# A spectral filter with attention: the prologue's work divided anew among the engines, and products of ones on TensorE

### Which function is being tuned?

```python
def _forward(x, q, sigmas, center_shift, gamma, beta):
    qfft = fft(q)[:, None, :];  xfft = fft(x)
    s = pad(x.sum(axis=1), 'edge')                 # sum over channels, for every batch
    for i in range(8):
        g = gaussian_kernel1d(sigmas[i, 0], center_shift[i, 0])      # 15 taps
        vfft = fft(broadcast(conv(s, g)))
        mx = mean(vfft); my = mean(qfft)           # over all batches
        cov = (vfft - mx) * (qfft - my)
        a = sum((vfft - mx) ** 2); b = sum((qfft - mx) ** 2)
        w = 1.0 - exp(-abs(cov / (a * b + 0.001)) * 0.1)
        outs.append(abs(ifft(qfft * (1.0 - w) + xfft * w)) + x)
    o = stack(outs, axis=2)                        # then batch norm over (batch, channel, filter)
    scores = einsum('bl,bckl->bck', q, o);  return einsum('bck,bckl->bcl', softmax(scores), o)
# layer 1: RMS norms, FiLM by q, self-attention, cross-attention to fside, gate, FFN
```

### Which lines change?

- GpSimd leaves the prologue: all half-sums, `edge_pdf`, `row_mask`, `taps_n` and `Qm` are made by VectorE, `Qsq` by ScalarE; all of `Fw` of group 0 is made by VectorE.
- `LATE` goes from 6 to 8; the late half-sums come as single-batch operations that also accumulate, which replaces the separate sums of x.
- The query is loaded alone, first on ScalarE's queue, and is turned before the widths and rows are needed; rows and mask change their queues; `w_min` is loaded ahead of the film tables.
- The folds into `w_min` and the squares of `src` go to ScalarE: the folds before the square root of the weights, the squares into group 0 and behind the last group.
- TensorE runs eight products of a tile of ones, 4, 1, 1 and 2 of them, up to the first spectrum. Masks and film products are placed anew.
- ScalarE takes all spectra out.

```diff
-LATE = 6
+LATE = 8
-layer_early = [(n_sq[:], ...), (n_s[:], ...), (w_min[:], tiles(d["mha_in_wT"]))]
+layer_early = [(w_min[:], tiles(d["mha_in_wT"])), (n_sq[:], ...), (n_s[:], ...)]
 # SyncE
+                sp.dma_start(row_space[0:B], d["t_rows"]).then_inc(rows_in, 16)
-                for loads, done in ((film_tables, film_in), (layer_early, early_in), (layer_src, src_in),
+                for loads, done in ((layer_early, early_in), (film_tables, film_in), (layer_src, src_in),
 # GpSimd
+                nc.gpsimd.memset(warm[:], 1.0).then_inc(consts, 1)
-                for n in range(EARLY_PAIRS, PAIRS):
-                    pool.wait_ge(x_in[x_group(2 * n + 1)], 16)
-                    for par, op in enumerate((ALU.add, ALU.subtract)):
-                        nc.gpsimd.tensor_tensor(D[:, 2 * n:2 * n + 2, par, :], XT[:, 2 * n:2 * n + 2, 0, :],
-                                                XT[:, 2 * n:2 * n + 2, 1, :], op).then_inc(late_half_ok, 1)
 # ScalarE
+                act.dma_start(q16[:], d["cond"]).then_inc(q_in, 16)
-                for n in range(EARLY_PAIRS + 1):
+                for n in range(PAIRS - 1):
                     spectrum_out(n)
                 nc.scalar.activation(unused[:, 1:2], one[:], ACT.Sqrt)
+                act.wait_ge(early_in, 16 * len(layer_early))
+                for i in range(3 * NT):
+                    kt, part = divmod(i, 3)
+                    norm_w = n_s if part else n_sq
+                    nc.scalar.activation(w_min[:, kt, part * L:(part + 1) * L], w_min[:, kt, part * L:(part + 1) * L],
+                                         ACT.Copy, scale=norm_w[:, kt:kt + 1]).then_inc(fold_ok, 1)
                 act.wait_ge(*ready("prod"))
...
                 odd_half(0)
+                source_squares(0, dead_square)
...
+                source_squares(1, od[:, 0, 0:NT * L].rearrange("p (t l) -> p t l", t=NT))
 # TensorE
+                def keep_busy(times):
+                    for i in range(times):
+                        nc.tensor.matmul(spectrum_bank(0, 0)[:, 0:L], warm[:, 0:P], warm[:], start=True, stop=True)
+                pe.wait_ge(consts, 3)
+                keep_busy(4)
                 pe.wait_ge(head_in, 16)
+                pe.wait_ge(q_in, 16)
                 # transposes of q16
+                keep_busy(1)
                 # Q
+                keep_busy(1)
                 # widths, rows
+                keep_busy(2)
                 spectrum(0)
 # VectorE
+                    else:
+                        for b in (2 * n, 2 * n + 1):
+                            i = b - 2 * EARLY_PAIRS
+                            for par, sign in enumerate((1.0, -1.0)):
+                                v = nc.vector.scalar_tensor_tensor(out=D[:, b, par, :], in0=XT[:, b, 1, :], scalar=sign,
+                                                                   in1=XT[:, b, 0, :], op0=ALU.mult, op1=ALU.add,
+                                                                   accum_out=late_pm[:, par, i:i + 1])
-                for n in range(4, EARLY_PAIRS):
+                for n in range(3, PAIRS - 1):
                     sum_and_difference(n)
-                for b in range(B - LATE, B, 2):
-                    v = late_sums(b, b + 2)
-                    if 0 <= n - FOLD0 < 3 * NT:
-                        fold_norm(n - FOLD0)
-                    if 0 <= n - (SQUARES0 - OWN * NT + 1) < OWN * NT:
-                        source_squares(n - (SQUARES0 - OWN * NT + 1))
```

More of the change, by code:

```diff
@@ L210, in build @@
         rs_ok = [sem(f"rs_ok{i}") for i in range(4)]
-        layer_early = [(n_sq[:], d["sq_norm_w"]), (n_s[:], d["s_norm_w"]), (w_min[:], tiles(d["mha_in_wT"]))]
+        layer_early = [(w_min[:], tiles(d["mha_in_wT"])), (n_sq[:], d["sq_norm_w"]), (n_s[:], d["s_norm_w"])]
         layer_src = [(src[b][:], tiles(d["fside"][b])) for b in range(OWN)]
@@ L349, in build @@
             x_in = [sem1(f"x_in{i}") for i in range(len(X_ENDS))]
-            consts, step, pool_step = sem1("consts"), sem1("step"), sem1("pool_step")
+            consts, step = sem1("consts"), sem1("step")
             made_ps, done_dve = sem1("made_ps"), sem1("done_dve")
[L352 to L355, removed]
+            half_ok = sem1("half_ok")
+            D_ps, D_sb = sem1("D_ps"), sem1("D_sb")
+            z_ok, pdf_ok, Qsq_ok = (sem1(n) for n in ("z_ok", "pdf_ok", "Qsq_ok"))
             root_ok, th_ok = sem1("root_ok"), sem1("th_ok")
@@ L366, in build @@
             turn_ps, turn_act, turn_dve = sem1("turn_ps"), sem1("turn_act"), sem1("turn_dve")
-            small_tables = [(q16[:], d["cond"]), (widths[:, 0:P], d["sigmas"].rearrange("p o -> o p")),
+            small_tables = [(widths[:, 0:P], d["sigmas"].rearrange("p o -> o p")),
                             (widths[:, P:2 * P], d["centers"].rearrange("p o -> o p"))]
@@ L374, in build @@
             PAIRS = B // 2
-            MADE_BY_PE = ("head", "Q", "norm", "sign", "edge", "turns", "late", "qy", "data", "partner", "corr", "mean",
+            MADE_BY_PE = ("q", "Q", "head", "norm", "sign", "edge", "turns", "qy", "late", "data", "partner", "corr", "mean",
                           "pair", "a", "rec", "xsum")
-            DONE_BY_DVE = ("head", "width", "qpm", "Q", "z", "rest", "norm", "edge", "turns", "late_pm", "S", "S_all",
-                           "rhs", "ZZ", "u", "prod", "rec", "arg", "wT", "Fw0", "mask")
+            DONE_BY_DVE = ("q", "qpm", "Q", "width", "z", "Qm", "edge_pdf", "row_mask", "rest", "norm", "edge", "turns",
+                           "qy", "S", "S_all", "rhs", "ZZ", "mask", "u", "prod", "rec", "arg", "wT", "Fw0_odd", "Fw0")
             def product(name):
@@ L584, in _, with source_squares @@
                 nc.scalar.activation(e, e, ACT.Exp, scale=-0.1 / L ** 2).then_inc(th_ok, 1)
-                spectrum_out(EARLY_PAIRS + 1)
+                spectrum_out(PAIRS - 1)
+                def source_squares(b, dead):
+                    act.wait_ge(src_in, 16 * OWN)
+                    for tt in range(NT):
+                        nc.scalar.activation(dead[:, tt], src[b][:, tt, :], ACT.Square, scale=L ** -0.5,
+                                             accum_out=ms[:, b, 0, tt:tt + 1]).then_inc(src_ms_ok, 1)
                 def film_out():
                     act.wait_ge(film_in, ALL_FILM)
-                    act.wait_ge(film_ps, 1)
+                    act.wait_ge(film_ps, 2)
                     for ft in range(NT):
@@ L666, in _ @@
                 sums = head_bank[:, 32:50]
+                def keep_busy(times):
[3 more added lines that the diff above has]
+                keep_busy(4)
                 pe.wait_ge(head_in, 16)
-                pe.wait_ge(small_in, 16 * len(small_tables))
-                pe.wait_ge(consts, 2)
+                pe.wait_ge(q_in, 16)
                 for lt in range(NT):
[L671 to L678, removed]
-                nc.tensor.matmul(sums[:, 17:18], all_columns(one[0:B, :]), q16[:, 0:1],
-                                 start=True, stop=True).then_inc(made_ps, 1)
+                    m = nc.tensor.transpose(head_bank[:, lt * B:(lt + 1) * B], q16[:, lt * P:(lt + 1) * P], head_eye[0:B, 0:B])
+                m.then_inc(made_ps, 1)
+                keep_busy(1)
                 pe.wait_ge(*ready("qpm"))
@@ L685, in _ @@
                 m.then_inc(made_ps, 1)
+                keep_busy(1)
+                pe.wait_ge(small_in, 16 * len(small_tables))
+                pe.wait_ge(rows_in, 16)
+                pe.wait_ge(consts, 2)
+                for i in range(2):
+                    nc.tensor.matmul(sums[:, i * KN:(i + 1) * KN], all_columns(one[0:1, :]),
+                                     widths[:, i * P:(i + 1) * P].rearrange("p (k b) -> p k b", k=KN)[:, :, 0],
+                                     start=True, stop=True)
+                nc.tensor.matmul(sums[:, 16:17], batch_rows, q16[:, 0:1],
+                                 start=True, stop=True)
+                nc.tensor.matmul(sums[:, 17:18], all_columns(one[0:B, :]), q16[:, 0:1],
+                                 start=True, stop=True).then_inc(made_ps, 1)
+                keep_busy(2)
                 spectrum(0)
                 pe.wait_ge(pdf_ok, 1)
-                pe.wait_ge(*ready("Q"))
+                pe.wait_ge(*ready("z"))
                 nc.tensor.matmul(side_bank[:, 0:KN], all_columns(one[0:TAPS, :]), taps[0:TAPS],
@@ L706, in _ @@
                 m.then_inc(made_ps, 1)
-                for n in range(3, EARLY_PAIRS + 1):
+                for n in range(2, 5):
                     spectrum(n)
-                pe.wait_ge(*ready("late_pm"))
+                pe.wait_ge(sel_in, 16)
+                for par in range(NT):
+                    m = nc.tensor.matmul(ps[7][:, par * B:(par + 1) * B], pairs[:, par], Qm[:, par, :],
+                                         start=True, stop=True)
+                m.then_inc(made_ps, 1)
+                for n in range(5, PAIRS - 1):
```

(83 more changed lines are left out.)

117 lines of the change are left out of this document (27 added, 90 removed).

### What did one profiled run look like?

How to read it: one execution, slowest core, us unless ns; L and a number is a source line. 1 busy time by engine, 2 the same in 40 slices (tenths; PEclk the granted TensorE clock), 3 DMA queues, 4 the chain that set the end, 5 groups by cost and what they waited for, 6 DMA issues and landing times.

```text
span 439.9 us, 6137 instructions; the slowest of 8 cores (433.1 to 439.9 us)
## 1 busy us (share of the span) xinstructions
PE 367.6 (84%) x2206; PEld 283.8 (65%) x2206; DVE 321.0 (73%) x603; ACT 277.6 (63%) x520; POOL 178.0 (40%) x136
## 2 busy tenths in 40 slices
PE   2859987886688788799999869878987888889997
PEld 2325865665567666577899646556755666668885
DVE  1695899999999999998875686965776475424443
ACT  1527489998989999997553623654654664542332
POOL 2730599988899999973200020400005000000100
PEclk9969999999989999999895787999998899999999
DMA  8999400000000000000300000000000000000000
GB/s 204 306 261 324 141 0 2 0 0 1 1 1 0 1 0 0 2 0 2 107 1 0 1 1 1 0 2 1 0 3 1 1 0 1 1 0 1 24 2 24
DMA packets 9410, 15.67 MB, mean 36 GB/s; under 512 B 1794, under 2 KB 6420, under 8 KB 9124
## 3 DMA queue, kind: packets, MB, share of 16 engines
q1 hardware_dynamic: 9136, 15.07, 11.5%
q0 software_dynamic: 208, 0.19, 0.3%
q10 hardware_dynamic: 36, 0.02, 0.0%
HBM read 14.88 MB, written 0.52 MB: 35 GB/s over the span
## 4 chain that ended last, share of the span: by engine, by line
PE 36%; DVE 10%; ACT 3%; issue 2%; ACTq 0%; DVEq 0%
PE bank L1792 6%; PE bank L234 5%; DVE mx L2152 4%; PE bank L1670 3%; PE bank L1723 3%; PE bank L1805 3%; PE bank L1684 3%; PE bank L1641 2%; PE bank L1832 2%; PE bank L1776 2%; PE bank L1709 1%; DVE oT L2141 1%; PE bank L1627 1%; PE bank L1711 1%; DVE MB L2159 1%
## 5 line engine op out<-in xcount | busy, mean ns | idle before, releaser
L777 PE MATMUL bank<-D,Fw 128*128 128x256 f32 x256 | 65.3, 399 | 27.6 <-POOL Fw L507 27.4
L777 PEld LDWEIGHTS bank<-D,Fw 128*128 128x128 f32 x256 | 47.0, 193 | 45.2 <-POOL Fw L507 38.6
L519 POOL TENSOR_TENSOR y<-y,o 128x1024 f32<-128x1024 f32 x28 | 66.5, 2375 | 14.8 <-ACT y L608 14.3
L791 PE MATMUL bank<-D,Fw 128*128 128x256 f32 x256 | 60.7, 380 | 0.0
L507 POOL TENSOR_TENSOR Fw<-Fh,wT 128x1024 f32<-128x1024 f32 x31 | 60.2, 1942 | 1.1 <-PE bank L791 1.1
L1337 POOL TENSOR_TENSOR rstd<-mse,mhalf 128x2 f32<-128x2 f32 x6 | 4.3, 719 | 134.7 <-DVE mse L2232 68.0
L2152 DVE TENSOR_REDUCE mx<-bank 128x2 f32<-128x512 f32 x64 | 41.1, 685 | 17.1 <-PE bank L1684 16.5
L791 PEld LDWEIGHTS bank<-D,Fw 128*128 128x128 f32 x256 | 48.3, 191 | 7.5 <-DVE so L1035 1.0
L1476 ACT ACTIVATE o<-bank 128x512 f32<-128x512 f32 x64 | 37.4, 595 | 24.8 <-PE bank L1711 22.6
L1017 DVE SCALAR_TENSOR_TENSOR y<-bank,q_half,od 128x1024 f32<-128x1024 f32 x32 | 40.8, 1277 | 5.5 <-ACT od L603 2.7
L603 ACT ACTIVATE od<-bank,q_half 128x1024 f32<-128x1024 f32 x32 | 35.3, 1104 | 10.8 <-PE bank L777 10.8
(11 more groups left out here) (336 smaller groups left out, 741.8 us busy)
## 6 DMA issues: line engine op xcount, KB each, us to landing
o<-in_xT SPq DMA_DIRECT2D x8, 512.0 KB, 10.7
w_gu<-in_gu_wT SPq DMA_DIRECT2D x1, 2048.0 KB, 16.4
w_down<-in_down_wT SPq DMA_DIRECT2D x1, 1024.0 KB, 14.8
w_min<-in_mha_in_wT SPq DMA_DIRECT2D x1, 768.0 KB, 9.2
w_qkv<-in_qkv_wT SPq DMA_DIRECT2D x1, 768.0 KB, 12.7
filmW<-in_film_wT SPq DMA_DIRECT2D x1, 512.0 KB, 13.0
src<-in_fside SPq DMA_DIRECT2D x2, 256.0 KB, 7.9
srcT<-in_fsideT SPq DMA_DIRECT2D x2, 256.0 KB, 12.2
```

The source lines that it names most:

```text
L519: nc.gpsimd.tensor_tensor(o_place(n, 1).rearrange("p (k c) -> p k c", k=GK), y[:, n % 3, 1, :].rearrange("p (k c) -> p k c", k=GK), XT[:, ...
L777: m = nc.tensor.matmul(odd_bank[:, k * C:(k + 1) * C], Fw[:, n % 2, 1, k, :], D[:, b, 1, :], start=True, stop=True)
L791: m = nc.tensor.matmul(even_bank(n)[:, k * C:(k + 1) * C], Fw[:, n % 2, 0, k, :], D[:, b, 0, :], start=True, stop=True)
```

### What were the times without the change?

| what | before |
| --- | --- |
| median of 3 runs | 442.23 us |
| the profiled execution's time | 441.67 us |
| its span on core 0 (all cores 433.1 to 439.9) | 439.9 us |
| busy share PE / DVE / ACT / POOL | 84% / 73% / 63% / 40% |
| mean granted TensorE clock, core 0 | 0.949 |
| GB/s moved in the first five slices of 11 us | 204, 306, 261, 324, 141 |
| 53 to 213 us: DVE / ACT / POOL busy of 160 us | 153.1 / 147.9 / 136.6 |
| 20 to 36 us: granted clock | 0.79 |
| 80 to 120 us: DVE / ACT busy of 40 us | 40.0 / 36.7 |

### What happened to the run time?

Run time went down by 3.2%.

The changed kernel took 428.34 us (427.17 to 429.52, 4 runs), the kernel before 442.34 us beside it: the ratio is 0.968, 95% interval 0.9642 to 0.9718, so 14.0 us less. The forecast was 427 us.

The account below looks back on a forecast made before the run. VectorE was taken to bound the prologue and the groups, with ScalarE the groups' limit after the change. 442.2 - 12 (prologue) - 4 (groups) = 426.2 us, given as 427 us, 8 times in 10 between 421 and 434.

Parts of the forecast that it names:

- The stall ends, about 6 us: Prologue: VectorE's piece of two operations, 7.25 us while GpSimd makes its six, no longer stalls; about 6 us saved.
- Q comes some 4 us earlier: Prologue: VectorE's copy of Q, at 10.80 us before, comes at 7 us, since cond no longer waits for rows and widths.
- S complete at 25 us: Prologue: VectorE's copy completing S, on which all weights rest, comes at about 25 us instead of 35.95 us, 11 us earlier.
- From S to the second group's first pass 15.3 us instead of 16.3 us: S to second group's first ScalarE pass: 15.3 us instead of 16.3 us, with masks and half the film products out.
- Prologue: 12 us gained: Prologue, up to the first group's filter weights: the earlier S and shorter way to the second group together gain 12 us.
- In the groups 4 us, because ScalarE becomes the limit: The 32 groups: VectorE loses six folds and four squares, 10.5 us; ScalarE, nearly full, becomes the limit, so 4 us gained.
- ScalarE's six folds fit before the root: Prologue: ScalarE's six folds, some 2.5 us, fit before the square root that it has to wait for.
- The products of ones: I count 0: Prologue: products of ones cost TensorE about 0.8 us each while it waits for loads anyway; effect on the time 0.

### Why was the prediction right, and where a step was wrong?

The time of 427 us was forecast and 428.34 us measured. The kernel became faster mainly through two parts of about the same size. One: GpSimd's half-sums left the prologue, where they had held one operation of VectorE for 6.66 us; the kernel before with this part alone took 435.9 and 438.0 us against 443.6 us. Two: ten operations left VectorE's full groups for ScalarE; the kernel before with this alone was 5.2 us faster, and the changed kernel with them put back took 436.2 us. A third, smaller part are the products of ones that TensorE runs ahead of its first spectrum: without them the changed kernel took 3.1 us more.

- "The stall ends, about 6 us." Right. S (the sums on which all weights rest) came 6.0 us earlier with that alone. Six useless operations of GpSimd added beside VectorE cost the changed kernel 6.4 us. Its size is no constant: one half-sum stood for 6.65 us on four cores of the kernel before and for 4.6 to 5.2 us on the others, and with the half-sums back on GpSimd in the changed kernel 2.4 us were lost, none of VectorE's half-sums standing for more than 1.79 us.
- "Q comes some 4 us earlier." Right as a time (10.4 to 6.7 us on the median core). How much of it counts was not tried; VectorE then waits for the first x load, 0.47 us on core 0.
- "S complete at 25 us." Nearly: 25.7 us on the median core. This is partly luck: two terms under it were off and cancelled. A late pair with running sums takes 1.38 us, not my 1.85 us, so four take 5.5 us and not 7.4 us. VectorE waited longer for TensorE than I had, 1.1 us ahead of its last pair and 1.4 us ahead of S on core 0.
- "From S to the second group's first pass 15.3 us instead of 16.3 us." Too low: 16.1 us on core 0. The masks and half of the film products did leave that way, but a new cost took their gain: TensorE's clock fell just ahead of group 0. Granted clock is the first number behind POOL or, as here with TensorE alone, behind its busy time; the changed kernel, core 0, then core 7, each followed by its odd products of group 0; last the kernel without the ones, core 1:

```profile
28.00:32.00 4.00, 3.84 (x22) 1.00 1.00 254
32.00:36.00 4.00, 2.39 (x8) 0.69 0.86 238
36.00:40.00 4.00, 4.00 (x21) 0.88 1.02 338
...
33.86 3.49 PE L755 MATMUL bank<-D,Fw 128*128 128x256 f32 x8 [1.61 <-DVE Fw L973]
...
28.00:32.00 4.00, 2.97 (x20) 1.00 0.99 272
32.00:36.00 4.00, 3.41 (x16) 1.00 0.92 267
36.00:40.00 4.00, 4.00 (x28) 1.00 1.06 362
...
32.59 1.99 PE L755 MATMUL bank<-D,Fw 128*128 128x256 f32 x8 [1.62 <-DVE Fw L973]
...
32.00:36.00 4.00, 2.38 (x15) 1.00 1.01 304
```

  On core 0 TensorE was busy 2.39 of 4 us and its clock fell to the lower of its two levels for part of the time; group 0's odd products took 3.49 us instead of 1.97 us. Core 7 kept the full 2.4 GHz, and started group 0's pass 10.2 us behind S instead of 11.7 us. What made the clock fall is not shown: TensorE stood idle for VectorE just as long on core 7 (1.62 us against 1.61 us), and core 1 without the ones was busy for the same 2.38 us at full clock. The Trainium skill, page "TensorE: Matmul & The Clock Gate", section "What's actually happening", says that "the default state is throttled, and activity releases the throttle". The late first spectra of the kernel without the ones agree, at 3.49 to 3.78 us against 1.88 to 1.98 us; of the fall ahead of group 0 these rows can't tell.
- "Prologue: 12 us gained." It was 10.5 us to the second group on core 0 (52.22 to 41.74 us), and 8.6 us to the first pass on the median core (46.0 to 37.4 us).
- "In the groups 4 us, because ScalarE becomes the limit." Right in kind, a little low in size. On core 0 from the second group's pass to the last 141.2 us became 136.3 us, 4.9 us less, and ScalarE's busy time in a stretch of 20 us rose from 18.52 to 19.79 us while VectorE's fell from 20.00 to 19.32 us. One reading under it was off: all six folds were taken at 1.20 us, but that is the mean of four of them, and the two others took 0.34 us each, so VectorE lost 8.8 us and not 10.5 us.
- "ScalarE's six folds fit before the root." Right: the root waited for VectorE's product (0.38 us on core 0), not for the folds.
- "The products of ones: I count 0." This step failed. Without them the kernel took 431.5 us, 3.1 us more. I had seen them as filling of idle time and looked at VectorE alone for the pace; but the small products of TensorE that VectorE waits for stand behind the first two spectra. Without the ones the first took 3.49 to 3.78 us on every core, with them 1.88 to 1.98 us on six of eight, and the clock records show the full clock from 12.6 to 19.0 us on, instead of from 4.1 to 6.2 us on seven of eight. The sum came out right because this was hidden in an S that I set by VectorE's work, as if TensorE were never slower; without the ones S came at 27.8 us, 2.1 us later, and the first pass of group 0 2.9 us later on the median core.

What the parts make singly does not add up exactly. From the kernel before the two large ones give 6.6 and 5.2 us, 11.8 of the 14.0 us; taken back from the changed kernel the parts (the half-sums, the folds and squares, the ones) cost 2.4, 7.9 and 3.1 us. Of the 7.9 us the groups hold 5.7 us; the rest stood ahead of them, where TensorE's first spectrum was slow on four cores instead of two. The part behind the groups, where the change adds only two squares and one small step on GpSimd, takes 240.4 to 247.5 us by how long a core's TensorE spends at the lower clock level (20.5 us and 31.4 us of it gave 240.9 and 246.0 us), so differences of 2 to 3 us between two kernels can't be put down to their edit alone. The earlier query, the small steps on VectorE and the new order of the film products were not tried singly.

### What carries over to other kernels?

Before an engine's help is counted as parallel work, look in the view of a line for one operation far above its own median: 6.66 us against 0.68 us gave the stall away, though VectorE counted as busy all that time. Work laid on GpSimd was not free for VectorE here, and work taken from a full engine counts fully only until the next one is full, which the busy time by stretches shows ahead of the change. Where short products of TensorE stand between other engines' steps, see from the length of its first large product what clock that gets, and try filling the wait ahead of it. Read such stages core by core, and the stages that the change hardly touches too: the part behind the groups differed by 5 us between the cores of one execution and took back a lead of 2.8 us that one core had won.

### What did the runs show of the hardware that was not expected?

- What GpSimd's additions cost VectorE was not one number. In the kernel before one half-sum was held for 4.64 to 6.66 us through several of GpSimd's in a row, on every core, and with useless operations on GpSimd beside the changed kernel the half-sums went alternately with them, at 1.47 us against 0.42 us for a 128x256 operation and with GpSimd's six stretched from 7.37 to 9.06 us. With GpSimd's half-sums put back into the changed kernel a reduction of 128x1024 beside them stayed at 1.15 us, while a one-input operation of 128x32 went once from 0.16 to 1.26 us.
- Eight products of a 128x256 tile of ones raised the clock for the first spectrum on six cores of eight, which then took 1.88 to 1.98 us; on cores 2 and 5 of the same execution it took about 3.0 us.
- Cores that ran the same program, with the same wait of 1.6 us on TensorE ahead of group 0, differed in their clock there (3.49 us against 1.99 us for the same products), and again behind the groups, where 27.3 us at the lower level on one core and 31.4 us on another went with 242.7 and 246.0 us.
